# Rebuilding the attention stage of a two-layer gated network: packs of 64 rows per batch, score products in pairs, another order of loads and halves

## The edit

- A pack has two planes, queries and keys, ordered by (batch, position in the head, term): each batch owns 64 partitions. A score product contracts over 64 partitions, and the products of the two batches of a pair follow each other on the two halves. The rows of the whole kernel are reordered to match.
- S1 leads by 12 pairs (24 heads). The maxima of a tile are turned one pair after its last S1 pair; VectorE, not GpSimd, splits them.
- VectorE now splits the terms of queries 0, 1 and of ctx 0, 1, 2; GpSimd those of queries 2, 3 and ctx 3. ScalarE, VectorE and GpSimd blank the packs; the blank of the values is a memset, not a load of 1 MB.
- The loads of w1, w2, W1, W3, A1, A3, B1, B3, B2 are issued by ScalarE; all but w1 once pack 0 is in. W2 and A2 stay on SyncE's queue.
- GpSimd makes the high and low halves of W1, W3, B1, B3 and both ternary weights during attention. B1, B3, B2 have a space of their own instead of the packs'.
- The two GELU steps of chunk 0 come after the last exponential, and its first TensorE products after the last S2 pair; before, they stood among the heads 54 to 62.

```diff
-LEAD = 27
-MAXIMA_LEAD = 7
+PAIRS = HEADS_ALL // 2
+LEAD = 12
+MAXIMA_LEAD = 4
+TERMS = ((1, 3, 2), (2, 4, 2), (1, 4, 3), (2, 5, 3), (0, 5, 5), (1, 5, 4))
+SLOT = 8
+SPLITS = {"dve": ((1, 0), (0, 0), (1, 1), (0, 1), (1, 2)), "pool": ((0, 2), (1, 3), (0, 3))}
...
-        for i in range(-LEAD, HEADS_ALL):
-            T, at = divmod(i + MAXIMA_LEAD, PER_TILE)
+        for n in range(-LEAD, PAIRS):
+            T, at = divmod(n + MAXIMA_LEAD, HEADS)
+            if n >= 0:
+                for b in range(2):
+                    place_of_head[2 * n + b] = len(ring)
+                    ring.append(("head", 2 * n + b))
             if at == 0 and 0 <= T < TILES:
                 place_of_maxima[T] = len(ring)
                 ring.append(("maxima", T))
-            if i + 1 in range(HEADS_ALL):
-                place_of_head[i + 1] = len(ring)
-                ring.append(("head", i + 1))
...
+        def plane_words(T):
+            return pack[:, T, :, :, :].rearrange("p k h l -> p (k h l)").bitcast(F32)
+        def blanked(eng, T):
+            if T == 0:
+                eng.wait_ge(sem("dve_blank"), 1)
+            elif T == 3:
+                eng.wait_ge(sem("pool_blank"), 1)
+            else:
+                eng.wait_ge(sem("act_blank"), T)
...
-                s = T
                 sp.wait_ge(sem(f"parts_out{T}"), 32)
-                terms = parts_dram[T].rearrange("t (d b r) l -> b t d (r l)", d=DH, b=2)
-                for b in range(2):
-                    for at, first, apart in ((0, 1, 2), (16, 1, 3), (32, 0, 5)):
-                        src = bass.AP(terms.tensor, terms[b, first].offset,
-                                      [[2 * HEADS * D, 2 * DH], [apart * P * D, 2], [1, HEADS * D]])
-                        sp.dma_start(pack[64 * b + at:64 * b + at + 16, s, 0:2 + b:1 + b, :, :].rearrange("p k h l -> p k (h l)"),
-                                     src).then_inc(sem(f"pack_in{s}"), 16)
+                blanked(sp, T)
+                terms = parts_dram[T]
+                for at, (q, k, apart) in enumerate(TERMS):
+                    src = bass.AP(terms.tensor, terms[q].offset, [[HEADS * D, 2 * DH], [apart * P * D, 2], [1, HEADS * D]])
+                    sp.dma_start(pack[at:P:SLOT, T, :, :, :].rearrange("p k h l -> p k (h l)"), src
+                                 ).then_inc(sem(f"pack_in{T}"), 16)
...
-            load("w1")
-            load_ones(0)
+            load_ones()
             store_parts(0)
             load_pack(0)
+            sp.dma_start(ident[:, :], t["ident_dram"]).then_inc(sem("ident_in"), 16)
             store_parts(1)
-            load_ones(1)
-            sp.dma_start(ident[:, :], t["ident_dram"]).then_inc(sem("ident_in"), 16)
             load_pack(1)
-            for u in range(2):
-                sp.dma_start(vT[:, u, :, :, :, :].rearrange("p a b h c -> p (a b h c)"), t["blank_dram"]
-                             ).then_inc(sem("vT_in"), 16)
+            load_values(0)
+            load_values(1)
             store_parts(2)
-            load_ones(2)
             load_pack(2)
             load_maxima(0)
-            load_values(0)
-            load("w2")
+            store_parts(3)
+            load_pack(3)
+            sp.dma_start(t["perm"][:, :, :, :], t["perm_dram"]).then_inc(sem("perm_in"), 16)
             sp.dma_start(t["powers"][:, :, :], t["last_dram"]).then_inc(prep("in_last"), 16)
-            load_values(1)
-            store_parts(3)
-            load_ones(3)
-            sp.dma_start(t["perm"][:, :, :, :], t["perm_dram"]).then_inc(sem("perm_in"), 16)
+            load_maxima(1)
             for n in ("Win", "Wout"):
                 sp.dma_start(t[n][:, :, :], t[n + "_dram"]).then_inc(prep("in_linear"), 16)
-            load_pack(3)
             sp.dma_start(t["bcol"][:, :], t["b_in_dram"]).then_inc(prep("in_linear"), 16)
             sp.dma_start(t["brow"][:, :], t["b_out_dram"]).then_inc(prep("in_linear"), 16)
-            load("W1")
-            load_maxima(1)
-            for n in ("W3", "A1", "A3"):
-                load(n)
+            load_maxima(2)
...
-            t["high_half"](pool, "W3")
+            for n in ("W1", "W3", "A1", "A3"):
+                t["high_half"](pool, n)
+            t["ternary"](pool, 0)
+            t["high_half"](pool, "B1")
+            t["low_half"](pool, nc.gpsimd, "W1")
             copy_values(2)
-            split_maxima(2)
-            t["ternary"](pool, 0)
-            t["high_half"](pool, "A1")
-            t["high_half"](pool, "A3")
-            split_maxima(3)
+            t["high_half"](pool, "B3")
+            t["low_half"](pool, nc.gpsimd, "W3")
+            t["ternary"](pool, 1)
             copy_values(3)
-            t["low_half"](pool, nc.gpsimd, "W1")
+            t["low_half"](pool, nc.gpsimd, "B1")
+            t["low_half"](pool, nc.gpsimd, "B3")
...
+            def load(n):
+                act.dma_start(t["nat"][n][:, :, :], t[n + "_dram"]).then_inc(prep("in_" + n), 16)
+            act.wait_ge(sem("nothing"), 1)
+            for T in (1, 2):
+                nc.scalar.copy(plane_words(T), nothing[:, :].to_broadcast([P, HEADS * D])).then_inc(sem("act_blank"), 1)
             for T in range(2):
                 normalize(T)
             act.wait_ge(sem("gains_in"), 16)
             nc.scalar.activation(t["tanh"][:, 0:4], t["g"][:, 0:4], ACT.Tanh).then_inc(sem("tanh"), 1)
             nc.scalar.activation(t["expd"][:, :], t["g"][:, 5:6], ACT.Exp, scale=-1.0).then_inc(sem("expd"), 1)
+            load("w1")
             for T in range(2, TILES):
                 normalize(T)
+            act.wait_ge(sem("pack_in0"), 16 * len(TERMS))
+            for n in ("w2", "W1", "W3", "A1", "A3", "B1", "B3", "B2"):
+                load(n)
...
+            nc.vector.memset(plane_words(0), 0.0).then_inc(sem("dve_blank"), 1)
-            blank_keys(0)
             statistics(0)
             split_context(dve, 0)
+            split_queries(dve, 0)
             statistics(1)
-            split_queries(dve, 0)
+            split_context(dve, 1)
             statistics(2)
             statistics(3)
-            split_context(dve, 1)
-            blank_keys(1)
+            split_queries(dve, 1)
             split_context(dve, 2)
...
+            def split_maxima(T):
+                flat = neg_max[:, T % 2, :, :, :].rearrange("p b h m -> p b (h m)")
+                dve.wait_ge(sem("max_done"), HEADS * (T + 1))
+                at_least(dve, sem("neg_turned"), T)
+                nc.vector.tensor_copy(neg_parts[:, :, 0, :], flat).then_inc(sem("neg_parts"), 1)
+                dve.wait_ge(sem("neg_parts"), 2 * T + 1)
+                nc.vector.tensor_tensor(neg_parts[:, :, 1, :], flat, neg_parts[:, :, 0, :], ALU.subtract
+                                        ).then_inc(sem("neg_parts"), 1)
...
+            def scores(out, T, b, k, h, side):
+                rows = slice(64 * b, 64 * b + 64)
+                return nc.tensor.matmul(out, pack[rows, T, side, h, k * P:(k + 1) * P], pack[rows, T, 1 - side, h, :],
+                                        start=True, stop=True)
+            def step(n):
+                if n >= 0:
+                    T, at = divmod(n, HEADS)
                     if at == 0:
                         pe.wait_ge(sem(f"neg_in{T % 2}"), 32 * (T // 2 + 1))
-                    wait_for_place(pe, r)
-                for k in range(2):
-                    if i >= 0:
-                        last = nc.tensor.matmul(s2[:, r % 3, k * D:(k + 1) * D], second[:, 1 + b2, k * P:(k + 1) * P],
-                                                second[:, 0, :], start=True, stop=True)
-                        if k == 1:
-                            last.then_inc(sem("s2_head"), 1)
-                    if j < HEADS_ALL:
-                        last = nc.tensor.matmul(s1[:, 2 * (n % 2) + b1, k * D:(k + 1) * D],
-                                                first[:, 0, k * P:(k + 1) * P], first[:, 1 + b1, :], start=True, stop=True)
-                        if b1 == k == 1:
-                            last.then_inc(sem("s1_done"), 1)
+                    places = [place_of_head[2 * n + b] for b in range(2)]
+                    for r in places:
+                        wait_for_place(pe, r)
+                    for k in range(2):
+                        for b in range(2):
+                            last = scores(s2[:, places[b] % 3, k * D:(k + 1) * D], T, b, k, HORDER[at], 1)
+                            if k == 1:
+                                last.then_inc(sem("s2_head"), 1)
+                m = n + LEAD
+                if m < PAIRS:
+                    T, at = divmod(m, HEADS)
+                    if at == 0:
+                        pe.wait_ge(sem(f"pack_in{T}"), 16 * len(TERMS))
+                        if T == 0:
+                            pe.wait_ge(sem("ones_in"), 32)
+                    at_least(pe, sem("max_done"), m - 1)
+                    for k in range(2):
```

(125 more changed lines are left out.)

143 lines of the change are left out of this document (54 added, 89 removed).

## What the kernel has to compute

```python
# per core: x, ctx are (8, 64, 256)
# attention of layer 0: 8 heads of 8 rows over 256 positions, with key = value = ctx
qk = einsum('bhdq,bhdl->bhql', heads(layernorm(x)), heads(ctx)) / sqrt(8)     # 64 score matrices of 256x256
x = x + tanh(g_xattn[0]) * gamma * einsum('bhql,bhdl->bhdq', softmax(qk), heads(ctx))
x = x + tanh(g_ffn[0]) * bitlinear(gelu(bitlinear(layernorm(x), w1)), w2)     # rms norm, 8-bit rows, ternary weights
x = x + tanh(g_xattn[1]) * layernorm(layernorm(x) + summary(ctx, decay, W_in, W_out))
x = x + tanh(g_ffn[1]) * experts(layernorm(x), Wg, W1, W2, W3, A1..3, B1..3)  # top 2 of 8, low-rank terms
```

## Baseline

| | before |
|---|---|
| time, median of 3 runs | 279.66 us (279.3 to 279.69) |
| profiled execution, its own time | 279.9 us |
| its slowest core, span | 278.2 us (other cores 272.8 to 277.6) |
| PE / DVE / ACT / POOL busy | 202.5 / 175.7 / 101.1 / 104.9 us |
| share of the 16 DMA engines, 28 to 42 us | 0.89, 176 GB/s |
| 70 to 84 us: PE busy, exponentials | 13.88 of 14 us, 20 |
| 140 to 154 us: PE busy, DVE busy, granted clock | 8.69, 12.95 us, 0.54 |
| 168 to 210 us: PE busy, granted clock | 38.5 of 42 us, 1.00 |

### Its profile

The page is one execution under the profiler, slowest core; times in us unless marked ns, Lnnn a source line. Parts: engine busy times, 40 slices in busy tenths (PEclk is TensorE's granted clock), DMA queues, the critical chain, the costliest instruction groups (busy, mean ns, idle before and its releaser), DMA issues. The chain is left out here.

```text
span 278.2 us, 4262 instructions; the slowest of 8 cores (272.8 to 278.2 us)
## 1 busy us (share of the span) xinstructions
PE 202.5 (73%) x1562; PEld 138.3 (50%) x1562; DVE 175.7 (63%) x390; ACT 101.1 (36%) x197; POOL 104.9 (38%) x148
## 2 busy tenths in 40 slices
PE   0006854676999996387529089898894879999995
PEld 0003323342556452144326038896783638888884
DVE  6735983893574187537798963878878437255651
ACT  2230002753674352964812076252331132323400
POOL 3698004404506021370344701873643000456500
PEclk9999999996999797759955759999999868999999
DMA  4877979887107000702100000000000010000001
GB/s 137 233 125 143 237 109 247 240 189 238 31 24 283 2 2 9 207 0 62 72 1 0 0 2 0 2 0 1 4 0 2 0 38 2 0 2 1 4 0 38
DMA packets 10415, 18.70 MB, mean 67 GB/s; under 512 B 1737, under 2 KB 6666, under 8 KB 10138
## 3 DMA queue, kind: packets, MB, share of 16 engines
q1 hardware_dynamic: 10394, 18.43, 25.4%
HBM read 15.94 MB, written 2.42 MB: 66 GB/s over the span
## 5 line engine op out<-in xcount | busy, mean ns | idle before, releaser
L469 DVE TENSOR_REDUCE neg_max<-bank 128x4 f32<-128x1024 f32 x32 | 38.1, 1220 | 24.3 <-PE bank L502 24.2
L401 ACT ACTIVATE probs<-bank 128x512 f32<-128x512 f32 x64 | 36.6, 600 | 45.9 <-PE bank L497 45.8
L502 PE MATMUL bank<-pack 128*128 128x256 bf16 x128 | 34.6, 353 | 24.9 <-DMA pack<-parts_scratch 22.6
L497 PE MATMUL bank<-pack 128*128 128x256 bf16 x128 | 31.2, 306 | 13.6 <-DMA pack<-neg_rows 9.0
L1485 PE MATMUL bank<-first,halves 128*128 128x256 bf16 x336 | 39.0, 273 | 0.0
L1485 PEld LDWEIGHTS bank<-first,halves 128*128 128x128 bf16 x336 | 32.9, 98 | 3.8
L1485 PE MATMUL bank<-early,halves 128*128 128x256 bf16 x216 | 31.4, 301 | 2.0 <-DVE first L1088 1.9
L502 PEld LDWEIGHTS bank<-pack 128*128 128x128 bf16 x128 | 14.0, 119 | 33.3 <-DMA pack<-parts_scratch 23.3
L497 PEld LDWEIGHTS bank<-pack 128*128 128x128 bf16 x128 | 12.8, 108 | 31.2 <-issue 10.7
L1088 DVE TENSOR_TENSOR first<-first,bank 128x256 f32<-128x256 f32 x28 | 11.6, 418 | 24.6 <-ACT first L921 16.9
L1485 PEld LDWEIGHTS bank<-early,halves 128*128 128x128 bf16 x216 | 22.0, 108 | 9.4 <-DVE first L1088 3.7
(11 more groups left out here) (191 smaller groups left out, 318.8 us busy)
## 6 DMA issues: line engine op xcount, KB each, us to landing
pack<-parts_scratch SPq DMA_DIRECT2D x24, 128.0 KB
first<-in_L_ffn_w_dram SPq DMA_DIRECT2D x2, 1024.0 KB, 8.6
first<-in_L_ffn_W_dram SPq DMA_DIRECT2D x2, 896.0 KB, 8.1
pack<-in_L_ffn_B_dram SPq DMA_DIRECT2D x2, 896.0 KB, 6.7
parts_scratch<-early SPq DMA_DIRECT2D x4, 384.0 KB, 7.5
rows<-in_rows_dram SPq DMA_DIRECT2D x4, 256.0 KB, 5.0
values<-in_blank_dram SPq DMA_DIRECT2D x2, 512.0 KB, 7.2
pack<-in_L_ffn_W_dram SPq DMA_DIRECT2D x1, 896.0 KB, 6.6
```

The lines of the kernel that those rows point to most:

```text
L401: nc.scalar.activation(probs[:, i % PROBS, :, :].rearrange("p a q -> p (a q)"), s2[:, place_of_head[i] % 3, :], ACT.Exp, scale=SCALE).then ...
L469: nc.vector.tensor_reduce(neg_max[:, T % 2, :, h, :], s1[:, 2 * (n % 2):2 * (n % 2) + 2, :].rearrange("p b (m l) -> p b m l", m=2), AX.X, ...
L497: last = nc.tensor.matmul(s2[:, r % 3, k * D:(k + 1) * D], second[:, 1 + b2, k * P:(k + 1) * P], second[:, 0, :], start=True, stop=True)
L502: last = nc.tensor.matmul(s1[:, 2 * (n % 2) + b1, k * D:(k + 1) * D], first[:, 0, k * P:(k + 1) * P], first[:, 1 + b1, :], start=True, sto ...
```

## Expected

The experts, TensorE-bound and untouched, start after attention and VectorE's serial chain: first exponential 38 us, 32 pairs at 1.45 to 84, GELU result 89, chain 54, first gate 143 instead of 171; 279.7 - 29 gives about 250 us, range 239 to 262.

## On the chip

The edit cost 4.5% of the run time.

The kernel became slower: 293.4 us (median of 10 runs) against 280.46 us for the kernel before in the same runs, a ratio of 1.045 (95% interval 1.0413 to 1.0487), where 250 us had been forecast. The profiled execution after took 293.55 us; its slowest core spans 291.8 us.

The account below looks back on a forecast made before the run.

Parts of the forecast that it names:

- from the last exponential to VectorE's read of the first GELU result: End of attention: exponentials end at about 84 us, GELU follows the last one, its result comes at about 89 us.
- The step from 143 us to 250: Experts' part, TensorE-bound and untouched: first gate at 143 instead of 171 us, 28 to 30 us gained, less 1 us.
- over 5 MB of weights poured in by ScalarE cost something only if everything slips: Start of attention: weights delay packs 1 to 3 and the maxima; S2 start past 60 us gives about 283 us.
- chance of slower 0.04: Whole kernel: the chance given to a slower result, beside 0.94 for faster and 0.02 for the same.
- its strongest rival: ScalarE's weight loads when packs and maxima are due: about 283 us if S2 starts past 60 us; chance of slower 0.04.
- the first exponential comes at about 38 us: Start of the second round of scores: first exponential 8 us earlier than the 46.3 us of before.
- a pair costs 1.45 us: Attention: at least 1.23 us by maxima and 1.2 by exponentials, estimated 1.45; 32 pairs end at about 84 us.
- attention ends 45 us earlier, and GELU follows its end: End of attention: exponentials end at about 84 us, GELU result at about 89 instead of 114.15 us.
- the chain from GELU to the first gate takes 54 instead of 57 us, by fewer waits and without the scaling of w2: VectorE's serial chain of chunk 0: same VectorE work, a few waits and w2's scaling lost, 54 instead of 57 us.
- products on 64 partitions may run side by side: Score products on TensorE in attention: possibly side by side, counted within the estimate of 1.45 us per pair.

## Review

### Why the prediction was wrong

The prediction was wrong in direction: 250 us were forecast, 293.4 measured against 280.46. It put the first gate of the experts at 143 us, from four terms; the trace has it at 183.9.

| term, us | forecast | measured |
|---|---|---|
| first exponential | 38 | 56.7 |
| 32 pairs of exponentials | 46.4 (1.45 each) | 71.7 (2.24 each) |
| from the last exponential to VectorE's read of the first GELU result | 5 | 4.0 |
| from there to the first gate | 54 | 51.5 |

The first two terms failed. (The step from 143 us to 250 holds but for rounding: 28 us earlier, less 1, gives about 252.) The main cause of the loss against the kernel before is the burst of weight loads that ScalarE issues while the packs (the score operands of a tile, which go out to DRAM and come back) and the first maxima are due: that burst alone made the kernel before 7.6 us slower.

- **Step: over 5 MB of weights poured in by ScalarE cost something only if everything slips; chance of slower 0.04.** The prediction named the burst as its strongest rival, priced it at 283 us if the second round of scores (the one that the exponentials read) started past 60 us, and left it out of its sum. The round started at 56.05 us, and the kernel took 293.4. ScalarE issued eight loads (5.4 MB) at 20.8 to 26.5 us, and SyncE's queue, which carries the chain store of parts, load of pack, load of maxima, found the DMA engines full (share 1.01, 292 GB/s, 28 to 42 us). The store of tile 2's parts held that queue for 20 us, with the first maxima stuck behind it. Issuing 3.3 MB of these loads in the same early burst in the kernel before, and nothing else, made that kernel 7.6 us slower (288.82 against 281.27 us). In the changed kernel, issuing all but w2 behind the fourth exponential gave 286.93 us, 6.5 less. The Trainium skill states in "DMA: Bandwidth & Descriptors", section "Issuing engines are not separate DMA queues", that loads started by different engines run on the same 16 DMA engines and interleave. The runs here agree.
- **Step: the first exponential comes at about 38 us.** It came at 56.7, which is 18.7 us of the miss. With most of the weights out of the way it came at 42.2, so without the burst this term would have been 4 us off. It also rested on a misreading: the 22.6 us that TensorE waits in the kernel before were taken as a wait for pack 1 that could be shortened, but they are the first wait of the kernel, for pack 0; it shrank only to 20.8.
- **Step: a pair costs 1.45 us.** This is the largest miss, 25.3 us over 32 pairs. From the first product of the second round (56.05) to the last maximum (101.7) 20 pairs took 2.28 us each, 16.6 us more in all (before, 19 pairs took 2.1 us each, from 45.4 to 86.1 us). Here VectorE was busy for 39.1 of 45.7 us. The 12 pairs behind the last maximum took 2.2 us each, and there TensorE, with the products of chunk 0 (the first half of the rows) among them, was busy for 24.2 of 26.7 us. The forecast had taken VectorE's maxima and ScalarE's exponentials as the floor. It left out that VectorE also got the scaling of w2 and the split of the maxima, that a delay of VectorE stops TensorE in the next pair, and that GpSimd's new work collides with VectorE's. These timelines of the changed kernel, GpSimd, VectorE and TensorE, show a collision and what follows it:

```profile
64.78 3.58 POOL L777 TENSOR_TENSOR halves<-first,halves 128x1792 bf16<-128x1792 f32 x1
...
80.94 4.54 POOL L777 TENSOR_TENSOR halves<-first,halves 128x1792 bf16<-128x1792 f32 x1
```

```profile
64.89 3.52 DVE L482 TENSOR_TENSOR neg_parts<-neg_max,neg_parts 128x32 bf16<-128x32 f32 x1
...
80.16 1.89 DVE L1346 TENSOR_SCALAR first<-first,tmp 128x2048 f32<-128x2048 f32 x1
82.08 4.47 DVE L1347 TENSOR_SCALAR first<-first 128x2048 f32<-128x2048 f32 x1
```

```profile
87.84 0.61 PE L492 MATMUL bank<-pack 64*128 64x256 bf16 x4 [6.36 <-DVE neg_max L472]
```

  A subtraction of 128x32 takes 0.19 us elsewhere and 3.52 here; it ends when GpSimd's ends (68.4 us). L1347, the second half of the scaling of w2, takes 1.23 us alone and 4.47 here, and TensorE waits 6.4 us for the maxima behind it. The maxima, which read PSUM, stay at 1.21 to 1.23 us throughout. "SBUF — State Buffer" of the Trainium skill, section "SBUF: two separate sides", describes an exclusive lock on a port pair shared by VectorE and GpSimd, in which the loser waits for the whole instruction; the rows agree. Zeros in place of GpSimd's four subtractions made the changed kernel 4.3 us faster (289.13 us). With the weights behind the fourth exponential and zeros for the subtractions together it took 281.81 us, 11.6 us less (the kernel before in the same runs took 280.43), so most of the 13 us of loss goes with these two.
- **Step: attention ends 45 us earlier, and GELU follows its end.** The last exponential ended at 128.4 us, about as before (129.5). GELU did follow it, but that is not what made it late: VectorE's chain of chunk 0, which starts at the last maximum, had its input ready only at 124.1 us. TensorE took that input up behind the last pair:

```profile
123.45 0.62 POOL L857 TENSOR_SCALAR xq<-d 128x512 bf16<-128x512 f32 x1 [2.90 <-DVE d L1191]
```

```profile
127.80 0.40 PE L1619 MATMUL bank<-identb,xq 128*128 128x128 bf16 x4
```

  So GELU's new place cost at most 3.7 us, read from the trace and not tried by itself, and both paths have to become shorter before GELU comes much earlier. Issuing the load of the first maxima ahead of the load of pack 2 moved last maximum, last exponential, first gate and end together, by 6 us (287.28 us).
- **Step: the chain from GELU to the first gate takes 54 instead of 57 us, by fewer waits and without the scaling of w2.** It took 51.5, and the size was nearly right, but the reason was wrong. The scaling of w2 stood at 107.9 to 110.4 us before, ahead of that stretch. What left it were three of GpSimd's subtractions, and with them these two instructions of VectorE in the kernel before, which take 0.17 and 0.16 us after the change:

```profile
151.25 3.45 DVE L1070 TENSOR_SCALAR sm<-sm 128x2 f32<-128x2 f32 x1 [0.16 <-POOL sm L856]
...
154.94 3.29 DVE L1277 TENSOR_TENSOR rw<-sm,rw 128x2 f32<-128x2 f32 x1
```

  Putting all four subtractions into that stretch, out of attention, made it 63.3 us and the kernel 296.7 us. The experts behind it took 107.9 us against 107.1, so that step held.
- **Step: products on 64 partitions may run side by side.** They do (see the last section), but no gain shows in the time: TensorE's busy time fell by 11.5 us while it waited for loads and for VectorE.

Open: what is left of the loss with both edits in place, 1.4 to 2 us of time and 3.6 us at the last maximum. There TensorE still waited 3.4 us for ScalarE, which was issuing the weights, 5.0 us for the second tile's maxima beside these weights (they are only moved and not gone), and 3.0 us for VectorE, which had scaled w2. The shorter lead (24 heads instead of 27) leaves 20 instead of 19 pairs behind the start of the second round. None of these was tried by itself. Part of the slow pairs is the clock, which was not isolated either: three pairs from 89.6 to 95.5 us took 1.97 us each at a granted clock of 0.50, where one at 1.00 took 1.17, an estimate of 2.4 us from these rows.

### What to carry to other kernels

A second issuing queue is not a second set of DMA engines: before issuing bulk loads early from it, list the small transfers on the critical path of the same 20 us, and issue the bulk behind them. Behind the first maxima alone this gained 1 us here, behind the fourth exponential 6.5. Ask which event starts the next serial chain (here the last maximum, with the end of attention 3.7 us behind it as the second bound), and price every edit at that event. Filler work for GpSimd is not free beside a busy VectorE: with zeros in place of four subtractions in the parallel stage the kernel was 4.3 us faster, and moving them into the serial one stretched it by 11.8 us. Look at the stretched neighbours, not at GpSimd's own time.

### What the runs showed of the hardware

- A load of 16 KB (the first negated maxima) beside several MB on the other queue took effect 9 us later in one run (issued at 41.4 us, first exponential 50.8), and PE waited 20.3 us for it in another, where it went out together with the weights. A store of 384 KB landed 4.7 us after its issue without the weights beside it and 20 us after its issue with them.
- Eight score products of 128x256 on 64 partitions, four on each half, keep TensorE for 0.54 us until its next work (97.32 to 97.86), where on 128 partitions four took 0.54 us (53.62 to 54.16). The granted clock was 1.00 at both places. The timeline of PE before, first and following row, and then after:

```profile
53.62 0.28 PE L497 MATMUL bank<-pack 128*128 128x256 bf16 x1
...
54.16 0.64 PE L534 MATMUL bank<-probs,values 128*32 128x256 f32 x8
```

```profile
96.69 0.64 PE L549 MATMUL bank<-probs,values 128*32 128x256 f32 x8
97.32 0.61 PE L492 MATMUL bank<-pack 64*128 64x256 bf16 x8
97.86 0.64 PE L549 MATMUL bank<-probs,values 128*32 128x256 f32 x8
```

- After a stop the same pair is slower. TensorE had waited 6.4 us, from 81.5 to 87.8, and the granted clock fell during the stop; then a pair took 1.97 us (89.57 to 91.54) at a clock of 0.50, the lower of its two levels (1.2 of 2.4 GHz), instead of 1.17 (96.69 to 97.86) at 1.00. Stretch, busy us of PE, PEld, DVE, ACT, POOL, granted clock, DMA share, GB/s:

```profile
89.57:91.54 1.97, 1.97 (x17) 0.64 (x16) 0.83 (x1) 0.32 (x1) 0.00 (x0) 0.50 0.00 0
96.69:97.86 1.17, 1.17 (x18) 0.52 (x16) 1.17 (x2) 1.10 (x3) 0.00 (x0) 1.00 0.14 53
```

- GpSimd loses in these collisions too: its subtraction of 3.58 us took 4.54 us where VectorE's scaling was under way when it began.
